# Second attention: ScalarE's reciprocal units ordered by head, with one exponential over three units

## What was changed

ScalarE's units of pairs 1 to 6 are ordered head by head instead of alternating. In those pairs the three logarithms of a head are followed by a single exponential over all three units (128 x 1542 elements) in place of three (128 x 514). TensorE's order is rearranged: the sums of a pair begin with key blocks 0 and 1, go in four groups of two key blocks, and VectorE's fourth denominator and the projection move to the end of the round. ScalarE's copy of the sums moves by one unit, behind unit 4 instead of unit 3. The first and the last pair keep the alternating units.

```diff
--- before.py
+++ after.py
@@ -318,9 +318,13 @@
 
 
 
-        A_UNITS = [(n % 2, 1 + n // 2) for n in range(6)]
+        A_ALTERNATE = [(n % 2, 1 + n // 2) for n in range(6)]
+        A_BY_HEAD = [(n // 3, 1 + n % 3) for n in range(6)]
         D_UNITS = [(m % 2, m // 2) for m in range(4)]
-        NA, ND = len(A_UNITS), len(D_UNITS)
+        NA, ND = len(A_ALTERNATE), len(D_UNITS)
+        joined = lambda p: 0 < p < NP_ - 1
+        a_unit = lambda p, n: (A_BY_HEAD if joined(p) else A_ALTERNATE)[n]
+        inverses_to = lambda p: sum(2 if joined(q) else NA for q in range(p))
 
         block = ctx.enter_context(nc.Block())
 
@@ -835,7 +839,7 @@
             def act_den(p, n):
                 k = p * NA + n
                 need(t, ln_done, k - 1)
-                h, jp = A_UNITS[n]
+                h, jp = a_unit(p, n)
                 den(p, h, 2 * jp, 2 * (k % 2))
                 den(p, h, 2 * jp + 1, 2 * (k % 2) + 1).then_inc(den_a, 1)
 
@@ -845,14 +849,15 @@
                 h, jb = D_UNITS[m]
                 den(p, h, jb, 4 + k % 2).then_inc(den_d, 1)
 
-            Z_ORDER = (2, 3, 4, 5, 6, 7, 0, 1)
+            z_order = lambda p: (2, 3, 4, 5, 6, 7, 0, 1) if p == NP_ - 1 else (0, 1, 2, 3, 4, 5, 6, 7)
 
             def z(p, *key_blocks):
 
+                order = z_order(p)
                 for jb in key_blocks:
                     for h in range(2):
                         mm = t.matmul(ps[h * D:(h + 1) * D, 6, 0:NQ], wf[:, p % 2, h, jb].rearrange("p a d -> p (a d)"),
-                                      r_buf[:, p % 2, h, jb, :], start=(jb == Z_ORDER[0]), stop=(jb == Z_ORDER[-1]))
+                                      r_buf[:, p % 2, h, jb, :], start=(jb == order[0]), stop=(jb == order[-1]))
                 return mm
 
             def output(p):
@@ -915,40 +920,32 @@
                 if p >= 2:
                     act_den(p, 0)
                     dve_den(p, 0)
+                    act_den(p, 1)
                 t.wait_ge(wf_done, p)
                 need(t, z_ev, p - 1)
-                t.wait_ge(r_act, (p - 1) * NA + 4)
+                t.wait_ge(r_dve, (p - 1) * ND + ND)
+                z(p - 1, 0, 1)
+                dve_den(p, 1 if p >= 2 else 3)
+                act_den(p, 2)
+                t.wait_ge(r_act, inverses_to(p))
                 z(p - 1, 2, 3)
-                if p >= 2:
-                    act_den(p, 1)
-                dve_den(p, 1 if p >= 2 else 3)
-                z(p - 1, 4)
-                act_den(p, 2)
-                z(p - 1, 5)
                 act_den(p, 3)
                 if p >= 2:
                     dve_den(p, 2)
-                t.wait_ge(r_act, p * NA)
-                z(p - 1, 6, 7)
-                if not last:
-                    if p >= 2:
-                        output(p - 2)
+                z(p - 1, 4, 5)
                 act_den(p, 4)
-                if 2 <= p and not last:
-                    dve_den(p, 3)
-                t.wait_ge(r_dve, p * ND)
-                z(p - 1, 0, 1).then_inc(z_ps, 1)
-                if last:
+                z(p - 1, 6, 7).then_inc(z_ps, 1)
+                if p >= 2:
                     dve_den(p, 3)
                 act_den(p, 5)
-                if last:
+                if p >= 2:
                     output(p - 2)
 
             t.wait_ge(wf_done, NP_)
             t.wait_ge(z_ev, NP_ - 1)
-            t.wait_ge(r_act, NP_ * NA - 2)
+            t.wait_ge(r_act, inverses_to(NP_) - 2)
             z(NP_ - 1, 2, 3, 4, 5)
-            t.wait_ge(r_act, NP_ * NA)
+            t.wait_ge(r_act, inverses_to(NP_))
             z(NP_ - 1, 6, 7)
             t.wait_ge(r_dve, NP_ * ND)
             z(NP_ - 1, 0, 1).then_inc(z_ps, 1)
@@ -1192,9 +1189,13 @@
                 a.activation(recip_view(p, n), ps[:, 2 * (k % 2):2 * (k % 2) + 2, 0:NQ], ACT.Ln).then_inc(ln_done, 1)
 
             def inverse(k):
+
                 p, n = divmod(k, NA)
+                if joined(p) and n % 3 < 2:
+                    return
                 a.wait_ge(ln_done, k + 1)
-                a.activation(recip_view(p, n), recip_view(p, n), ACT.Exp, scale=-1.0).then_inc(r_act, 1)
+                v = r_buf[:, p % 2, n // 3, 2:, :] if joined(p) else recip_view(p, n)
+                a.activation(v, v, ACT.Exp, scale=-1.0).then_inc(r_act, 1)
 
             def copy_sums(p):
                 a.wait_ge(z_ps, p + 1)
@@ -1216,7 +1217,7 @@
                 if k + 1 < NP_ * NA:
                     log(k + 1)
                 inverse(k)
-                if k % NA == NA - 3 and k > NA:
+                if k % NA == NA - 2 and k > NA:
                     copy_sums(k // NA - 1)
             a.wait_ge(o_ps, NP_)
             a.copy(o_t[:, P - 1:], ps[:, 7, 0:NQ]).then_inc(o_ev, 1)
```

## What the kernel has to compute

```python
qkv = x @ w_qkv + b_qkv
q, k, v = (to_heads(t) for t in split(qkv, 3))
q = elu(q) + 1
k = elu(k) + 1
rot_q, rot_k = apply_rope(q), apply_rope(k)
attn_num   = einsum('bhid,bhjd->bhij', rot_q, rot_k)
attn_denom = einsum('bhid,bhjd->bhij', q, k)
out = einsum('bhij,bhjd->bhid', attn_num / attn_denom, v)
return out @ w_out + b_out
```

## Where the time went without the edit

| what | value |
|---|---|
| device time, median of three | 261.46 us |
| span of the profiled execution (slowest core) | 258.9 us |
| spans of the 8 cores in it | 254.0 to 258.9 us |
| TensorE busy | 229.1 us (89%) |
| VectorE busy | 167.2 us (65%) |
| ScalarE busy | 142.5 us (55%) |
| VectorE reciprocals L1551, x32 | 54.8 us, mean 1750 ns |
| ScalarE logarithms L1192, x48 | 28.8 us, mean 601 ns |
| ScalarE exponentials L1197, x48 | 30.4 us, mean 635 ns |
| TensorE sums L854, x256 | 35.7 us, mean 394 ns |
| TensorE denominators L832, x128 | 22.2 us, mean 285 ns |

### Its profile

One profiled execution on the slowest core, in us unless ns is written; L12 is line 12 of the kernel. 1 busy time (PEld: TensorE's weight loads), 2 busy tenths in 40 slices (PEclk: granted clock), 3 DMA queues, 4 the chain that ended last, 5 costly groups with the idle time before them and its releaser, 6 DMA issues.

```text
span 258.9 us, 4843 instructions; the slowest of 8 cores (254.0 to 258.9 us)
## 1 busy us (share of the span) xinstructions
PE 229.1 (89%) x1913; PEld 157.5 (61%) x1913; DVE 167.2 (65%) x274; ACT 142.5 (55%) x276; POOL 91.8 (35%) x103
## 2 busy tenths in 40 slices
PE   7599954999999999997689998886679999999994
PEld 2577733667689996575578996654354444444543
DVE  3723059478642219989957255878765999999743
ACT  1124624586661107897436033446669999999522
POOL 1000018366836602455526003637901334444000
PEclk9659995699999999999979999999779999999999
DMA  6997999900487000000001280016442000000000
GB/s 159 269 190 229 225 293 175 158 3 4 167 170 157 4 3 0 3 0 3 0 4 29 70 147 0 3 32 121 95 103 79 0 3 0 4 1 0 3 0 20
DMA packets 14962, 18.91 MB, mean 73 GB/s; under 512 B 1020, under 2 KB 12188, under 8 KB 14620
## 3 DMA queue, kind: packets, MB, share of 16 engines
q1 hardware_dynamic: 14940, 18.61, 31.1%
HBM read 14.85 MB, written 3.75 MB: 72 GB/s over the span
## 4 chain that ended last, share of the span: by engine, by line
PE 63%; DVE 14%; DMA 12%; ACT 4%; issue 4%; SPq 1%; POOL 1%; DVEq 0%; ACTq 0%
PE ps L854 13%; PE ps L645 12%; PE ps L832 6%; PE ps L635 5%; DMA rm<-relative 4%; PE ps L591 4%; PE ps L594 4%; PE ps L607 3%; DMA arena<-in_fold 3%; PE ps L574 2%; DVE sm L1295 2%; DMA rm<-key_parts 2%; PE ps L863 2%; PE ps L616 2%; DVE fbuf L1347 2%
## 5 line engine op out<-in xcount | busy, mean ns | idle before, releaser
L1551 DVE RECIPROCAL arena<-ps 128x257 f32<-128x257 f32 x32 | 54.8, 1750 | 9.1 <-PE ps L832 9.1
L854 PE MATMUL ps<-arena,pt 128*64 128x257 f32 x256 | 35.7, 394 | 0.0
L1192 ACT ACTIVATE arena<-ps 128x514 f32<-128x514 f32 x48 | 28.8, 601 | 5.7 <-PE ps L832 5.5
L645 PE MATMUL ps<-wvo,arena 128*128 128x128 f32 x256 | 30.7, 277 | 0.0
L1197 ACT ACTIVATE arena<-arena 128x514 f32<-128x514 f32 x48 | 30.4, 635 | 0.0
L645 PEld LDWEIGHTS ps<-wvo,arena 128*128 128x128 f32 x256 | 29.4, 192 | 0.8
L438 POOL TENSOR_TENSOR sm<-sm,mx 128x512 f32<-128x512 f32 x16 | 16.7, 1044 | 37.0 <-DVE mx L1299 37.0
L433 POOL TENSOR_TENSOR rm<-rm,mask 128x1024 f32<-128x1024 f32 (+1 forms) x6 | 11.0, 1846 | 42.7 <-DMA rm<-relative 42.7
L832 PE MATMUL ps<-xw,rm 72*128 72x257 bf16 x128 | 22.2, 285 | 3.2 <-DMA rm<-key_parts 2.6
L607 PE MATMUL ps<-kt,qt 128*32 128x128 f32 x512 | 18.6, 290 | 4.9 <-DVE sm L1295 4.9
L1312 DVE COPY arena<-ps 128x512 f32<-128x512 f32 x16 | 10.8, 682 | 18.0 <-PE ps L635 18.0
(11 more groups left out here) (175 smaller groups left out, 382.3 us busy)
## 6 DMA issues: line engine op xcount, KB each, us to landing
rm<-relative SPq DMA_DIRECT2D x16, 256.0 KB, 7.9
relative<-fbuf SPq DMA_DIRECT2D x8, 264.0 KB, 2.6
xw<-normalised SPq DMA_DIRECT2D x4, 512.0 KB, 16.7
rest_in<-in_rest SPq DMA_DIRECT2D x1, 1541.5 KB, 17.1
rm<-key_parts SPq DMA_DIRECT2D x3, 384.0 KB
rm<-key_parts SPq DMA_DIRECT2D x6, 192.0 KB
band<-in_band SPq DMA_DIRECT2D x1, 1028.0 KB, 11.2
xw<-rotated SPq DMA_DIRECT2D x8, 128.5 KB, 2.7
```

The source lines that it names most:

```text
L645: mm = t.matmul(ps[:, Y_BANKS[k // 2], (k % 2) * P:(k % 2 + 1) * P], zh[:, h, k * P:(k + 1) * P], wvo[:, h, :], start=(h == 0), stop=(h == ...
L854: mm = t.matmul(ps[h * D:(h + 1) * D, 6, 0:NQ], wf[:, p % 2, h, jb].rearrange("p a d -> p (a d)"), r_buf[:, p % 2, h, jb, :], start=(jb == ...
L1192: a.activation(recip_view(p, n), ps[:, 2 * (k % 2):2 * (k % 2) + 2, 0:NQ], ACT.Ln).then_inc(ln_done, 1)
L1551: d.reciprocal(r_buf[:, p % 2, h, jb, :], ps[:, 4 + k % 2, 0:NQ]).then_inc(r_dve, 1)
```

## Timing with the edit

The kernel now needs 1.5% more time.

The changed kernel took 264.74 us (median of four runs, 264.24 to 267.15) against 261.17 us before (median of four). The ratio is 1.0151, with a 95% interval of 1.010 to 1.0201: slower by 1.5%, some 3.9 us (the medians differ by 3.57). Behind the second attention's loop nothing moved: from the first matmul of the last pair's sums to the end of the span every core took 17.26 to 17.35 us, before and after. The loop itself began at 188.7 to 193.6 us before and at 187.7 to 192.5 us after, so no shift ahead of it shows within that spread.

The account below looks back on a forecast made before the run. TensorE bounded the old loop; a longer cycle through VectorE's fourth reciprocal was to bind (+1.9 us), with +0.7 and 0.3 us for the copy: about +2.9 us, less a little for the edges, giving 264.1 us, range 261.8 to 265.8.

Parts of the forecast that it names:

- TensorE bounds the loop, and shorter ScalarE work brings nothing by itself: Loop over head pairs: TensorE's unbroken chain sets the 7.06 us round; ScalarE and VectorE each wait a little for it.
- Four groups of sums in place of five could save 0.25 us a round: TensorE's sums: one split fewer could shrink a round by about 0.25 us, to 6.8 us.
- The cycle through the fourth reciprocal, 7.44 us, binds in five rounds for 1.9 us: Sums needing VectorE's late fourth inverse: a 7.44 us cycle, 0.38 us over the old round, for pairs 2 to 6: +1.9 us.
- ScalarE's own loop through the long exponential, about 7.3 us, is just hidden: ScalarE's cycle in the loop over head pairs: estimated at about 7.3 us, just hidden, with no time added.
- The late copy costs the last pair 0.7 us and the second round 0.3 us: ScalarE's moved copy of the sums: last pair's sums wait, about +0.7 us; second round delayed by about 0.3 us.
- I take off a little for shorter rounds at the edges: Last step of the sum: a little off the total of about +2.9 us, for shorter rounds at the loop's edges.

## Looking back

### Why the prediction held, and where its terms were off

**Main cause.** The changed kernel is slower by 1.5% (264.74 against 261.17 us). The largest part is TensorE's order: the sums of a pair now begin with the key blocks that VectorE inverts, while the denominator of VectorE's fourth block is issued only behind the last group of sums of the round before. Each round then holds four groups of sums with the denominators between them, that fourth denominator, a reciprocal of 1.78 us and 0.14 us of way back, in series: 7.52 us where it was 7.06. With that denominator issued one group earlier and nothing else changed, the round fell to 7.16 us and the kernel to 262.94 us (0.5% over the kernel before on the same chip, in place of 1.5%).

**The whole loss, in parts.** On cores at full clock the loop, from the first pair's first sum to the last pair's first sum, grew from 48.00 to 51.86 us, by 3.86 us. Undoing one part after the other gives: last copy of the sums behind one more logarithm and exponential, 51.86 - 50.71 = 1.15 us; fourth denominator late, 50.71 - 48.91 = 1.80 us; the other copies one unit late, 48.91 - 48.11 = 0.80 us; joined exponential and order by heads, 48.11 - 46.79 = 1.32 us; and against these the new order of TensorE as such, 46.79 - 48.00 = -1.21 us. The parts have these sizes only in this sequence of undoing, since the late reciprocal hides ScalarE's loop: with the exponentials apart and all else left as changed, the loop took 51.99 us, no less than with them joined.

**TensorE bounds the loop, and shorter ScalarE work brings nothing by itself.** Right, and more than that. With the exponentials unjoined and all else left as changed, the round stayed at 7.52 us. With the fourth denominator one group earlier and all copies back in their old place, the joined exponential lengthened the round from 6.81 to 7.06 us: TensorE stood for it in every round, though ScalarE was busy only 6.34 of the 7.06 us. One operation of 1.5 us on 1542 columns hands over its first unit only when the third is done. The Trainium skill (Perfetto Trace Analysis, Optimizing Scalar/DVE Operations) says that grouping operations helps when the engine is saturated, and that breaking them up may let work end sooner when an unsaturated engine causes bubbles on others. This case's trace agrees with the second half: in the kernel with the fourth denominator early and the copies in their old place, the loop took 48.11 us with the exponentials joined and 46.79 us with them apart (262.19 and 260.78 us in all).

**Four groups of sums in place of five could save 0.25 us a round.** Right: a round of 6.81 us was measured in place of 7.06, once the late denominator, the late copies and the joined exponential were out. In the changed kernel it never showed.

**The cycle through the fourth reciprocal, 7.44 us, binds in five rounds for 1.9 us.** The mechanism was right: TensorE waited for VectorE five times, 0.64 us each. The size was a little low: 7.52 us. The first group after a wait takes 1.09 us on the chain, not 1.02, and the way back 0.14 us, where about 0.1 had been put down. Five rounds at 0.46 us over the old ones are 2.3 us. When the fourth denominator was issued earlier, 1.8 us came back, because ScalarE's loop is next.

**ScalarE's own loop through the long exponential, about 7.3 us, is just hidden.** Nearly right: it is 7.16 us, seen when the reciprocal left the chain. The 7.3 us was stated without its terms, so that it came close says little. And the loop was not hidden everywhere. Between the second and the third pair's first sums, after a stage without VectorE's wait, TensorE stood for the exponential, and that stage took 7.88 us. The 0.36 us beyond 7.52 was not in the sum.

**The late copy costs the last pair 0.7 us and the second round 0.3 us.** The first term was under-sized: with that copy alone put back, the stage from the seventh to the last pair's sums shrank by 1.15 us (7.31 to 6.16 us). Against the kernel before it grew by 0.68, since 0.47 us of saving by the new order sat under it; that the net came near 0.7 is luck. The second term failed as a mechanism. The stage from the first to the second pair's sums did grow, by 0.51 us (6.08 to 6.59). But it stayed at 6.59 with the copies back in their old place too, so the copy is not its cause in the changed kernel. The new order puts a second ScalarE unit's denominators ahead of the sums there, and they wait 0.33 us for a logarithm; that is read from the trace and was not tried alone. The copy does bind there when the exponentials are apart: the stage then took 7.09 us with the late copies and 6.59 with the old ones.

**The steps that failed** were that copy's delay of the second round, and the last of the sum: "I take off a little for shorter rounds at the edges". It brought 2.9 us down to 2.6; the edges were longer, not shorter. Between the 2.9 us and the 3.86 us of the stages lie the wait for the exponential between the second and the third pair's first sums (0.36 us), 0.08 us in each of five rounds (0.4) and 0.2 us ahead of the second pair. The range of 261.8 to 265.8 us held the time all the same, since the main term, the cycle through the reciprocal, had been found by following the order through one whole round.

### What to carry to other kernels

When the order of a software pipeline is changed, write down for each consumer at the head of a round where its producer is issued, and add up the loop: issue, engine time, way back, and everything of the in-order engine in between. A saving of switches on the bounding engine is real only if no such loop is longer than the new round. Joining small operations delays the first result until the last is done. Here that cost TensorE 0.25 us a round where ScalarE did not bind, so look at who waits for the first part before joining.

### What the runs showed of the hardware

- The time for which TensorE's clock stays low at the start of the loop differs from core to core by microseconds. In the changed kernel core 2 ran the loop in 51.86 us and core 4 in 54.83 us; all of the difference lies between the first and the second pair's sums (6.59 and 9.55 us). Before, that stage was 6.08 to 7.55 us on the eight cores; with one profiled execution of each kernel it stays open whether the new order lengthens the slow stretch. TensorE had waited 2.4 us for keys on core 4, and then, though busy nearly all the time, was granted half of full speed, 1.2 GHz, from 184 to about 194 us, before 2.4 GHz came back. The length of the wait does not order the cores: core 5 waited 3.6 us, was at 1.2 GHz for some 3 us, and ran that stage in 6.59 us. For core 4 (stretch: length, PE, PEld, DVE, ACT, POOL busy, clock, DMA share, GB/s):

```profile
185.00:190.00 5.00, 4.96 (x23) 2.73 (x22) 3.79 (x3) 3.21 (x7) 0.00 (x0) 0.50 0.62 166
190.00:195.00 5.00, 5.00 (x24) 1.98 (x24) 1.77 (x1) 2.68 (x4) 0.00 (x0) 0.59 0.14 44
195.00:200.00 5.00, 4.35 (x34) 1.99 (x30) 3.21 (x2) 4.21 (x7) 2.78 (x3) 1.00 0.00 0
```

  This spread of 3 us is three quarters of the whole effect of the change, so a comparison of whole times alone would have told little of a term of 1 us. The stages of a core at full clock told all of them.

- A ScalarE operation over three times the columns takes 2.4 times as long (1.50 us for 1542 against 0.62 for 514), but successive operations of 514 columns already start 0.5 us apart. In its place in the queue the joined one takes 1.38 us up to the start of the next, three single ones 1.5 us, so joining saves ScalarE little: with the copies and the fourth denominator early, it was busy 6.34 us a round with the exponentials joined and 6.59 us with them apart.
